# Replanning the order of TensorE's work with the durations seen in the trace

## The edit

Only the model is changed: its starting times, its durations, and two rules for when a fill can start (its bank must be free, and its inputs there). No instruction, tile, buffer or semaphore is changed, and neither are the order of the first 23 fills nor the constants `STALL`, `SLACK` and `LATE_TO`. What the model decides by these numbers, the place of each maxima tile, late fill and attention step in the lists, can change anywhere. The core of the diff:

```diff
+    EARLY = False
+    TO_STACK = (10500, 10500)
...
-    now = {"pe": 8000.0, "dve": 0.0, "act": 0.0, "misc": 0.0}
+    now = {"pe": 5200.0, "dve": 8300.0 if EARLY else 11400.0, "act": 6500.0, "misc": 0.0}
...
+    PE_TIME = {"kq": 1640, "v": 1670, "h": 1660, "y": 1750, "lt": 1950, "wr": 200, "lg": 300}
+    HOP = 200
...
-            t = max(t, exp_end[(k[0], 1)] + (500 if diagonal[k[0]] else 0))
+            t = max(t, exp_end[(k[0], 1)] + (800 if diagonal[k[0]] else 60))
         elif what == "mx":
-            t = max([t] + [stack_at.get(i, 1e9) for i in stacks_of(mx_tiles[k[0]][0])] + taken[-2:-1])
+            t = max([t] + [stack_at.get(i, 1e9) for i in stacks_of(mx_tiles[k[0]][0])] + [e + 60 for e in taken[-2:-1]])
...
+        elif what == "fill":
+            i = at_fill[k[0]]
+            t = max(t, free_at.get(i - NB, 0))
+            if k[0][0] == "x":
+                t = max(t, 8400 if k[0][1] < 2 else x_at[0])
+            elif k[0][0] in ("kq", "v"):
+                j = kq_items[k[0][1]][2] if k[0][0] == "kq" else k[0][1] // 2
+                t = max(t, free_at[at_fill[("x", 2 * j + 1)]])
...
-            engine("pe", 0, {"kq": 1290, "h": 1290, "y": 1720}[k[0][0]] // PARTS_OF[k[0][0]])
+            engine("pe", 0, PE_TIME[k[0][0]] // PARTS_OF[k[0][0]])
...
-            exp_end[k] = engine("act", engine("pe", 0, 2 * w / 2.4) + 70, 120 + 2 * w / 1.2)
+            exp_end[k] = engine("act", engine("pe", 0, 30 + max(100, w / 2.4) * 2) + HOP, 150 + 2 * w * 0.859)
...
-            engine("pe", 0, 4 * (HALF - P * max(0, kb - HB * units[u][1])) / 2.2)
+            engine("pe", 0, 200 + 4 * (HALF - P * max(0, kb - HB * units[u][1])) / 2.3)
...
-            taken.append(engine("dve", engine("pe", 0, w / 2.4) + 70, 75 + w / 0.96))
+            full_tile = units[u][1] and mx_tiles[k[0]][3] == 0
+            taken.append(engine("dve", engine("pe", 0, max(100, w / 2.4)) + HOP, 690 if full_tile else 233 + w * 1.05))
             if k[0] + 1 == mx_end[u]:
-                split_at[u] = engine("dve", 0, 450)
+                split_at[u] = engine("dve", 0, 900 if units[u][1] else 430)
...
-            now["misc"] = engine("act", engine("pe", 0, 220) + 70, 480)
-            m_ready[k[0]] = now["misc"] + 2800
+            now["misc"] = engine("act", engine("pe", 0, 300) + HOP, 570)
+            m_ready[k[0]] = now["misc"] + 3300
...
-                    stack_at[i] = end + 6000
+                    stack_at[i] = end + TO_STACK[min(i // 2, 1)]
+                    end = free
...
+            if k[0] == (("wq", 0) if EARLY else ("x", 1)):
+                engine("dve", 0, 1850)
+            if k[0] == (("kq", 1) if EARLY else ("x", 1)):
+                x_at.append(engine("dve", 0, 1800) - 300)
+            if kind in ("lg", "v") and i == 0:
+                engine("dve", 0, 500)
+            elif k[0] == ("v", 2):
+                engine("dve", 0, 2000)
```

More of the change, by code:

```diff
@@ L109, in stacks_of @@
         return [i for i, (w, c, jj) in enumerate(kq_items) if c == g * G // 8 and (jj == j or (jj < j and w == "k"))]
+    EARLY = False
+    TO_STACK = (10500, 10500)
+    x_at = []
     pe_jobs = []
     late = fills[N_PRE:]
-    now = {"pe": 8000.0, "dve": 0.0, "act": 0.0, "misc": 0.0}
+    now = {"pe": 5200.0, "dve": 8300.0 if EARLY else 11400.0, "act": 6500.0, "misc": 0.0}
     taken, exp_end, m_ready, split_at, stack_at = [], {}, {}, {}, {}
+    free_at = {}
     PARTS_OF = {"kq": 3, "h": 3, "y": 4}
+    PE_TIME = {"kq": 1640, "v": 1670, "h": 1660, "y": 1750, "lt": 1950, "wr": 200, "lg": 300}
+    HOP = 200
     rows_due = []
@@ L164, in put @@
             if k[0] == last_step[u]:
-                engine("act", now["pe"], 480)
+                engine("act", now["pe"] + HOP, 590)
         elif what == "mx":
             u, w = mx_tiles[k[0]][0], mx_tiles[k[0]][4]
-            taken.append(engine("dve", engine("pe", 0, w / 2.4) + 70, 75 + w / 0.96))
+            full_tile = units[u][1] and mx_tiles[k[0]][3] == 0
+            taken.append(engine("dve", engine("pe", 0, max(100, w / 2.4)) + HOP, 690 if full_tile else 233 + w * 1.05))
             if k[0] + 1 == mx_end[u]:
-                split_at[u] = engine("dve", 0, 450)
+                split_at[u] = engine("dve", 0, 900 if units[u][1] else 430)
@@ L171, in put @@
                 rows_due.append(u)
         elif what == "m":
-            now["misc"] = engine("act", engine("pe", 0, 220) + 70, 480)
-            m_ready[k[0]] = now["misc"] + 2800
+            now["misc"] = engine("act", engine("pe", 0, 300) + HOP, 570)
+            m_ready[k[0]] = now["misc"] + 3300
         elif what == "turn":
-            now["misc"] = engine("dve", engine("pe", 0, 220) + 70, 600)
+            now["misc"] = engine("dve", engine("pe", 0, 550) + HOP, 750)
         elif what == "hT":
-            now["misc"] = engine("act", engine("pe", 0, 220) + 70, 480)
+            now["misc"] = engine("act", engine("pe", 0, 550) + HOP, 590)
@@ L179, in put @@
         elif what == "out":
-            now["misc"] = engine("dve", engine("pe", 0, 860) + 70, 600)
+            now["misc"] = engine("dve", engine("pe", 0, 900) + HOP, 690)
         elif what == "fill":
             kind, i = k[0]
-            length = {"kq": 1290 // n_parts, "v": 1290, "h": 1290 // PARTS_OF["h"], "ht": 220, "y": 1720 // PARTS_OF["y"], "lt": 1100}.get(kind, 220)
-            end = engine("pe", 0, length) + 70
+            end = engine("pe", 0, PE_TIME.get(kind, 600) // n_parts) + HOP
@@ L185, in put @@
             if kind in SPLIT or kind == "kq":
-                end = engine("act", end, 1150 if kind == "kq" else 480)
-                end = engine("dve", 0 if kind == "kq" and i > 3 else end, 1800 if kind == "kq" else 600)
+                end = engine("act", end, 1370 if kind == "kq" else 590)
+                free = end
+                end = engine("dve", 0 if kind == "kq" and i > 3 else end, 1850 if kind == "kq" else 680)
                 if kind == "kq":
-                    stack_at[i] = end + 6000
-            else:
-                end = engine(reader[kind], end, 600 if reader[kind] == "dve" else 480)
+                    stack_at[i] = end + TO_STACK[min(i // 2, 1)]
+                    end = free
+            else:
+                end = engine(reader[kind], end, {"dve": 690, "act": 590}[reader[kind]])
@@ L192, in put @@
+            free_at[at_fill[k[0]]] = end
+            if k[0] == (("wq", 0) if EARLY else ("x", 1)):
[6 more added lines that the diff above has]
+                engine("dve", 0, 2000)
             if at_fill[k[0]] >= N_PRE:
-                now["misc"] = end - (1800 if kind == "kq" else 0)
+                now["misc"] = end
```

## The computation

```python
def _L0_attn_ref(X, Wq, bq, Wk, bk, Wv, bv, Wo, bo):      # 16 heads of 16
    Q = (X @ Wq.T + bq).reshape(B, S, H, d_head) * scale
    K = (X @ Wk.T + bk).reshape(B, S, H, d_head) * scale
    V = (X @ Wv.T + bv).reshape(B, S, H, d_head)
    scores = jnp.einsum('bqhd,bkhd->bhqk', Q, K)           # causal mask, softmax
    ...
    return out @ Wo.T + bo

def _L0_ffn_ref(x, A, B, Wr, br):                          # 8 experts, rank 64
    probs = jax.nn.softmax(x_flat @ Wr.T + br)             # best expert, its weight
    h = jnp.einsum('nd,erd->ner', x_flat, A)
    y = jnp.einsum('ner,eor->neo', h, B) * SCALING         # chosen expert * weight
    ...

x = x + _L0_attn_ref(xn, ...) + _L0_ffn_ref(xn, ...)
```

## The kernel as it stood

| what | value |
|---|---|
| median of 3 runs | 224.85 us (222.24 to 227.71) |
| the profiled execution: its time / its span | 224.68 us / 222.8 us |
| TensorE busy | 192.8 us (87%) |
| VectorE busy | 153.6 us (69%) |
| ScalarE busy | 107.1 us (48%) |
| GpSimd busy | 32.2 us (14%) |
| chain that ended last | TensorE 64%, VectorE 19%, DMA 7%, issue 5% |

### Profiler output for the unedited kernel

The page is one execution under the profiler, slowest core; times in us unless marked ns, Lnnn a source line. Parts: engine busy times, 40 slices in busy tenths (PEclk is TensorE's granted clock), DMA queues, the critical chain, the costliest instruction groups (busy, mean ns, idle before and its releaser), DMA issues.

```text
span 222.8 us, 3485 instructions
## 1 busy us (share of the span) xinstructions
PE 192.8 (87%) x1204; PEld 100.6 (45%) x1204; DVE 153.6 (69%) x459; ACT 107.1 (48%) x159; POOL 32.2 (14%) x62
## 2 busy tenths in 40 slices
PE   0387998766995988789999999999999999999954
PEld 0366696334542544443445442354434332665442
DVE  2778679987878489887887888878887875012212
ACT  0436464032742731029644576637663977466620
POOL 8029000000120220000022001210012002223300
PEclk9999999997999999999999999999999999999965
DMA  6791898969376450000000000000000000000202
GB/s 188 237 195 44 288 248 293 231 184 275 87 201 141 161 128 0 0 1 3 0 0 6 1 0 0 4 0 0 3 1 1 1 4 0 1 3 0 94 3 94
DMA packets 18275, 17.41 MB, mean 78 GB/s; under 512 B 3562, under 2 KB 17202, under 8 KB 18258
## 3 DMA queue, kind: packets, MB, share of 16 engines
q1 hardware_dynamic: 18258, 17.19, 27.8%
HBM read 9.71 MB, written 7.34 MB: 77 GB/s over the span
## 4 chain that ended last, share of the span: by engine, by line
PE 64%; DVE 19%; DMA 7%; issue 5%; ACT 2%; SPq 2%; POOLq 0%; POOL 0%; DVEq 0%
PE bank L1051 14%; PE bank L967 14%; PE st L1037 11%; DVE masked L794 6%; PE bank L951 5%; PE bank L856 5%; PE st L856 5%; PE bank L1022 3%; DVE pm L792 2%; DMA q_stack<-mrow 2%; DMA stack_scratch<-parts 2%; DMA bias_q<-in_L_attn_bq 2%; PE bank L1000 2%; DVE rest L723 1%; DVE xnT L717 1%
## 5 line engine op out<-in xcount | busy, mean ns | idle before, releaser
L669 ACT ACTIVATE prob<-st 128x1024 f32<-128x1024 f32 (+3 forms) x96 | 73.6, 812 | 46.8 <-PE st L1037 46.7
L794 DVE CUSTOM_DVE_ANT_0 masked<-bank,causal 128x128 bf16<-128x128 f32 (+3 forms) x128 | 60.1, 486 | 9.6 <-PE bank L967 9.2
L967 PE MATMUL bank<-k_stack,q_stack 96*128 96x512 bf16 (+3 forms) x192 | 55.4, 335 | 9.0 <-DVE pm L794 5.7
L792 DVE TENSOR_REDUCE pm<-bank 128x1 f32<-128x512 f32 x64 | 44.1, 689 | 14.4 <-PE bank L967 13.6
L581 POOL TENSOR_SCALAR_AFFINE_SELECT prob<-prob 128x512 f32<-128x512 f32 x32 | 20.3, 635 | 168.8 <-ACT prob L669 168.8
L1037 PE MATMUL st<-q_stack,k_stack 98*128 98x512 bf16 (+3 forms) x192 | 42.5, 326 | 2.2 <-DMA q_stack<-mrow 2.2
L967 PEld LDWEIGHTS bank<-k_stack,q_stack 96*128 96x128 bf16 x192 | 16.2, 98 | 54.8 <-DVE pm L794 34.5
L1051 PE MATMUL bank<-prob,v_aug 128*32 128x512 f32 (+3 forms) x384 | 40.7, 497 | 0.2 <-POOL prob L581 0.2
L1037 PEld LDWEIGHTS st<-q_stack,k_stack 98*128 98x128 bf16 x192 | 17.1, 98 | 11.9 <-DMA q_stack<-mrow 2.4
L951 PE MATMUL bank<-b_T,hmT 128*128 128x256 f32 x64 | 17.0, 388 | 0.0
L856 PE MATMUL bank<-a_T,xnT 128*128 128x512 f32 x48 | 15.2, 435 | 0.1
(11 more groups left out here) (98 smaller groups left out, 174.8 us busy)
## 6 DMA issues: line engine op xcount, KB each, us to landing
stack_scratch<-parts SPq DMA_DIRECT2D x8, 384.0 KB, 3.8
k_stack<-stack_scratch SPq DMA_DIRECT2D x4, 768.0 KB, 5.7
q_stack<-stack_scratch SPq DMA_DIRECT2D x4, 768.0 KB, 6.2
stack_scratch<-parts SPq DMA_DIRECT2D x8, 256.0 KB, 3.8
x_sb<-in_L_attn_X SPq DMA_DIRECT2D x2, 512.0 KB, 4.5
stack_scratch<-parts SPq DMA_DIRECT2D x8, 128.0 KB, 4.7
out_dram<-x_sb SPq DMA_DIRECT2D x4, 256.0 KB, 2.1
prob<-in_L_ffn_A SPq DMA_DIRECT2D x1, 512.0 KB, 6.5
```

The costliest lines, as they stand in the source:

```text
L669: nc.scalar.activation(prob[:, s % NP, 2 * hp:2 * hp + 2, 0:w], st[hp][:, :, 0:w], ACT.Exp)\
L792: nc.vector.reduce_max(pm[:, u % 2, 0, h, b:b + 1], src[:, 0:w], AX.X).then_inc(mx_taken, 1)
L794: nc.vector.tensor_tensor_reduce(out=masked[:, i % 2, 0:w], in0=src[:, 0:w], in1=causal[:, HALF - w:HALF], scale=1.0, scalar=LOW, op0=ALU. ...
L967: nc.tensor.matmul(mx_bank[i % 2][:, 0:w], stack["q"][0:KR, hh, qb * P:(qb + 1) * P], stack["k"][0:KR, hh, k0:k0 + w], start=True, stop=Tr ...
```

## Measured

The kernel now needs 5.8% more time.

The changed kernel takes 236.34 us (235.24 to 237.81) against 225.97 us of the kernel before in the same rounds: ratio 1.058 (1.043 to 1.073). The ratio leaves out the slow executions, over 1.5% above the fastest of the same kernel: 227.1 and 227.71 us of the kernel before. The profiled execution has a span of 235.1 us where it was 222.8 us, so 12.3 us are to be found. The two programs have the same 1204 matmuls; only their order differs. Lines of the kernel after stand 25 further down: L967 is now L992, L792 and L794 are L817 and L819.

The account below looks back on a forecast made before the run. Only TensorE's idle or lower-clock time could be won, 11.0 us of it idle from 40 to 100 us. Half of 5.8, about 1 and about 0.5 us made 4.4; 224.85 - 4.4 gave about 220.5 us, range 214 to 226.

Parts of the forecast that it names:

- half of TensorE's waits for maxima tiles: Between 40 and 100 us: half of 5.8 us of TensorE waits on maxima tiles whose bank VectorE had not read goes.
- a part of a wait for the row of maxima: Between 40 and 100 us: about 1 us of the 2.2 us wait for maxima going to the query stack goes.
- a recovered clock: Stretch at granted clock 0.83: about 0.5 us comes back if the gap ahead of it closes.
- VectorE's free time between 50 and 80 us: VectorE busy only 21.5 of 30 us there; it could partly take the next unit's maxima; no separate gain given.
- From 100 us on: From 100 to 120 us TensorE is busy 19.90 of 20 us, so a better plan has nothing to take.
- the way to a slower kernel: Stacks believed 4.5 us later hold back first maxima and scores; late fills spent early; about 229 us; slower by over 2%: 0.12.

## Looking back

### Why the prediction was wrong

The forecast was 220.5 us, 1.9% under the 224.85 us then known of the kernel before, from half of TensorE's waits for maxima tiles, a part of a wait for the row of maxima, and a recovered clock. The time went from 225.97 to 236.34 us.

**The main cause.** The order planned with the longer durations loses time on both sides of the first scores (the first score tile of the first attention unit). In the profiled execution they come 7.5 us later. From there to the first scores of the last unit it loses 7.0 us more, 5.0 of them in a stretch that work was moved into; the end is 2.2 us shorter by its clock, which leaves 12.3 us. In all, TensorE is idle for 37.4 us in the span in place of 30.0, that is 7.4 of the 12.3 us. The other 4.9 us are longer busy time for the same 1204 matmuls (197.7 us in place of 192.8), at a mean granted clock of 0.939 in place of 0.972.

With only the order behind the first scores changed the kernel took 228.44 us against 223.99 (ratio 1.022, 1.011 to 1.032). With only the order up to them changed, its four executions went from 223.96 us at a granted clock of 0.983 to 229.73 us; in the fastest, whose trace was kept, the first scores came 3.6 us later than in the kernel before, and those of the third unit 1.5 us later. So what the opening costs by itself is not settled. Nor was it tested which of the plan's changed numbers (durations, starting times, or the two rules for fills) made it choose this order.

**Behind the first scores** the 5.0 us are shown at full clock. Up to the third unit's first scores TensorE waits for VectorE and ScalarE anyway, so work that stands there is nearly free. The new plan puts less there (184 instructions where there were 205, 2 fills and 4 maxima tiles fewer), and the stretch gets no shorter: 41.04 us against 41.62 in the run that had the old order up to the first scores and the new one behind, at a granted clock of 0.96 and 1.00. The moved work is paid in the next 104 us, where TensorE is the limit: 109.14 us in place of 104.16, at a granted clock of 1.00 in both. Of these 5.0 us, 3.2 are the moved work and 1.8 new idle time. With the order changed only between the first scores and the third unit's, the old order behind them paid too: its first stretch took 30.64 us in place of 24.89, with 20 instructions more.

**Up to the first scores** the new order costs 3 us at nearly the same clock. Counted from the first transposes of the rows of `x`, the old order took 47.2 to 47.7 us in four kernels, and the new one 50.2 us in the run with the old order behind it, at a granted clock of 0.94. In the changed kernel the same list of TensorE took 54.4 us, at 0.86. Some of the 3 us is a first maxima tile that stands 2 fills too early: TensorE waits 2.1 us for the query stack, and with the first two tiles alone moved there in the old order the stretch took 48.9 us and the kernel 226.46 us (ratio 1.012, 0.997 to 1.026). With these two tiles alone put back in the new order the kernel took 235.24 us. What else in the opening's order costs time, and what lowers the clock there, was not isolated.

**Which steps failed:**

- Half of the 5.8 us of waits for maxima tiles was to go, because a plan with longer maxima would set something else in front of them. They rose, from 5.8 to 10.2 us between 45 and 205 us and from 8.2 to 10.5 us over the whole span. The step took it as given that better numbers place the tiles better. Breaking up the two longest of these waits, by moving VectorE's cuts alone, does not remove them either: the longest fell from 2.7 to 1.5 us, and the sum over the span stayed at 10.5 us.
- VectorE's free time between 50 and 80 us was to take maxima of the next unit. It was busy for 19.2 of these 30 us, where it had been busy for 21.5.
- From 100 us on, it was said, a better plan has nothing to take. True, but there was something to lose, which the sum put at nothing: 5.0 us, by work that was moved there.
- About 0.5 us was to come back from a stretch with a granted clock of 0.83. The clock fell instead, to 0.65 from 50 to 60 us, and the busy time of the span grew by 4.9 us.
- The wait of 2.2 us for the row of maxima was read rightly: the sum took 1 us of it, and all of it is gone from the new trace.
- As the way to a slower kernel the forecast named first maxima tiles that are held back because the plan believes the stacks arrive later, at 229 us. They came earlier in the list, not later, and neither the work moved out of the waiting stretch nor the lower clock was among its rivals.

In the changed kernel the granted clock is 0.65 to 0.85 in the stretches from 50 to 100 us, with waits of at most 2.7 us, 4.8 of 9.2 us in all for maxima banks. The Trainium skill, in "TensorE: Matmul & The Clock Gate", section "A second HAM failure mode: psum-queue depth-cycling", says of another kernel that short idles between groups of matmuls while PSUM banks are cycled make the clock swing between half and full rate. This trace is in line with it, but does not show that these waits are the reason: the kernel before has waits for the same banks, up to 1.4 us, at 0.83 to 1.00.

### What to carry to other kernels

Truer durations in a planner don't make a better order by themselves: the rules that choose (how early a fill may go, what stands between two tiles) were left as they were, and the result was 5.8% slower. Before trusting a new static order, count what it places in the stretches where the busiest engine waits anyway; whatever left them here was paid at full price later. Cut two traces at events of the program, not at equal times: two stretches at full clock here then agreed to 0.01 us between kernels with the same order, so a change of order could be priced without statistics.

### What the runs showed of the hardware

A wait can be followed by matmuls at half their rate, and not each time. In the changed kernel the eight transposes of one weight ran in two halves, ahead of the 2.10 us wait for the query stack and behind it:

```profile
33.26 0.60 PE L887 MATMUL st<-ident,prob 128*128 128x128 f32 x4
35.96 0.37 PE L992 MATMUL bank<-k_stack,q_stack 96*128 96x128 bf16 x2 [2.10 <-DMA q_stack<-stack_scratch]
36.18 1.09 PE L887 MATMUL st<-ident,prob 128*128 128x128 f32 x4
36.92 2.76 PE L881 MATMUL st<-wv_T,xnT 128*128 128x256 f32 x12
```

The four took 0.60 us ahead and 1.09 us behind. In the run with the same opening and the old order behind, the wait was 2.13 us, and the second four took 0.63 us:

```profile
34.90 0.27 PE L1042 MATMUL bank<-k_stack,q_stack 96*128 96x128 bf16 x2 [2.13 <-DMA q_stack<-stack_scratch]
35.12 0.63 PE L937 MATMUL st<-ident,prob 128*128 128x128 f32 x4
```

So one order has several times: from its first maxima tile to the first scores the opening of the changed plan took 28.49 us in one execution, with TensorE busy for 21.83 at a granted clock of 0.74, and 25.67 us in another, busy for 18.87 at 0.88. The last stretch of the kernels shows it too, with the same 94 matmuls: 17.83 us at a clock of 0.97, 20.05 us at 0.78.
